# Setup of a two-network graph kernel: the table of projected rows goes first, with four buffers and stores from SyncE, and VectorE's flag and key work is cut up between its bias additions

### What does this kernel compute?

```python
# network 0: messages from node rows and edge features, mean per target node
h = jnp.concatenate([x[dst], edge_attr_64], axis=1)         # 128 + 64 features
h = jax.nn.relu(h @ W1a + b1a) @ W1b + b1b
agg = jax.ops.segment_sum(h, src, num_segments=n) / jnp.maximum(cnt, 1.0)[:, None]
z = jax.nn.relu(jnp.concatenate([x, agg], axis=1) @ W2a + b2a) @ W2b + b2b
x = layernorm(x + z)
# network 1: three normalised graph convolutions with self loops
h = jax.nn.relu(x @ lin0_w + lin0_b)
for l in range(3):
    agg = jax.ops.segment_sum((h @ conv_w[l])[src] * norm[:, None], dst, num_segments=n) + conv_b[l]
    h = jax.nn.relu((agg - bn_mean[l]) * jax.lax.rsqrt(bn_var[l] + 1e-5) * bn_gamma[l] + bn_beta[l])
x = layernorm(x + h @ lin1_w + lin1_b)
```

### What was edited?

`xc`, `pr` and the PSUM tiles get four buffers instead of two. SyncE alternates: load of chunk k, then store of chunk k - 3; the loop on ScalarE's queue that stored the table is gone. VectorE starts with the bias additions, and the flag, key and index work is cut into functions that are called after the bias addition of a given slot; the bodies of these functions are the same statements as before. The clear of `degree[:, ZEROS:]` moves from VectorE to GpSimd, between two pieces of zeros. SyncE's `from_row` stores come behind the last table store.

```diff
@@ -40,6 +40,8 @@
 GROUPS = [range(q, min(q + 3, TILES)) for q in range(0, TILES, 3)]
 ZEROS = 1536
 EARLY = 4
+DEEP = 4
+SLOTS = 25
 RING = 4
 MARGIN = 2
 NODES_A = 8
@@ -217,7 +219,7 @@
         def sb(name, shape, dt=F32):
             return ctx.enter_context(nc.sbuf_tensor(name, shape, dt))
 
-        xc, pr = sb("xc", [P, 2, CHUNK]), sb("pr", [P, 2, QUARTERS, FEATURES])
+        xc, pr = sb("xc", [P, DEEP, CHUNK]), sb("pr", [P, DEEP, QUARTERS, FEATURES])
         whole_index, short_index = sb("whole_index", [P, 2, EDGES], I32), sb("short_index", [P, 2, EDGES], I16)
         EDGE_TILES = SUPERS * TILES
         dst_c, next_c = sb("dst_all", [P, SUPERS, TILES], I32), sb("dst_next", [P, SUPERS, TILES], I32)
@@ -238,11 +240,11 @@
         chunk_end, after = sb("chunk_end", [P, NCHUNK]), sb("after", [P, NCHUNK], I32)
         short = sb("short", [P, NCHUNK])
         worst, worse = sb("worst", [P, 4]), sb("worse", [P, 2])
-        ps = [ctx.enter_context(nc.psum_tensor(f"ps{b}", [P, QUARTERS, FEATURES], F32)) for b in range(2)]
+        ps = [ctx.enter_context(nc.psum_tensor(f"ps{b}", [P, QUARTERS, FEATURES], F32)) for b in range(DEEP)]
         sem = lambda name: ctx.enter_context(nc.semaphore(name))
         weights_in, rest_in = sem("weights_in"), sem("rest_in")
-        x_in = [sem(f"x_in{b}") for b in range(2)]
-        stored = [sem(f"p_stored{b}") for b in range(2)]
+        x_in = [sem(f"x_in{b}") for b in range(DEEP)]
+        stored = [sem(f"p_stored{b}") for b in range(DEEP)]
         index_in, shortened, index_stored = sem("whole_index_in"), sem("shortened"), sem("index_stored")
         from_moved, span_in = sem("from_moved"), sem("span_in")
         dst_in, steps, reduced = sem("dst_all_in"), sem("wide_steps"), sem("wide_reduced")
@@ -257,17 +259,25 @@
         def _(sp):
             sp.dma_start(w1x[:, :], ins["W1a"][0:FEATURES, :]).then_inc(weights_in, 16)
             sp.dma_start(b1a_r[:, :], ins["b1a"].rearrange("(a n) -> a n", a=1).to_broadcast([P, FEATURES])).then_inc(weights_in, 16)
-            for b in range(2):
+            for b in range(DEEP):
                 sp.sem_inc(stored[b], 16)
-            for c in range(NCHUNK):
-                sp.wait_ge(multiplied, c + 1)
-                sp.dma_start(xc[:, c % 2, :], ins["xT"][:, c * CHUNK:(c + 1) * CHUNK]).then_inc(x_in[c % 2], 16)
+            for k in range(NCHUNK + DEEP - 1):
+                if k < NCHUNK:
+                    sp.wait_ge(multiplied, k + 1)
+                    sp.dma_start(xc[:, k % DEEP, :], ins["xT"][:, k * CHUNK:(k + 1) * CHUNK]).then_inc(x_in[k % DEEP], 16)
+                c = k - (DEEP - 1)
+                if c >= 0:
+                    sp.wait_ge(biased, c + 1 + DEEP)
+                    sp.dma_start(p_table[c * CHUNK:(c + 1) * CHUNK, :].rearrange("(q p) n -> p q n", p=P),
+                                 pr[:, c % DEEP, :, :]).then_inc(stored[c % DEEP], 16)
             sp.wait_ge(steps, FROM_READY)
             for g in range(SETS):
                 sp.dma_start(from_row[:, g * LANES:(g + 1) * LANES].rearrange("a p -> p a"), last_i[0:LANES, g:g + 1]).then_inc(from_moved, 16)
             sp.wait_ge(from_moved, 16 * SETS)
             sp.dma_start(t["from_i"][:, :], from_row).then_inc(from_moved, 16)
             sp.wait_ge(from_moved, 16 * SETS + 16)
+            for b in range(DEEP):
+                sp.wait_ge(stored[b], 16 * ((NCHUNK + DEEP - 1 - b) // DEEP + 1))
 
         @block.gpsimd
         def _(pool):
@@ -301,19 +311,21 @@
             for j, (table, at, width) in enumerate(pieces):
 
                 if j > EARLY:
-                    pool.wait_ge(multiplied, 2 + (j - EARLY) * NCHUNK // (len(pieces) - EARLY))
+                    pool.wait_ge(multiplied, DEEP + (j - EARLY) * NCHUNK // (len(pieces) - EARLY))
                 pool.dma_start(table.rearrange("(p a) c -> p (a c)", p=P)[:, at:at + width], degree[:, 0:width]).then_inc(zeroed, 16)
+                if j == min(2 * EARLY, len(pieces) - 1):
+                    nc.gpsimd.memset(degree[:, ZEROS:], 0.0)
             pool.wait_ge(steps, ALL_STEPS)
             nc.gpsimd.partition_all_reduce(most[:, :], beyond[:, :], P, bass.bass_isa.ReduceOp.max).then_inc(reduced, 1)
             pool.wait_ge(zeroed, 16 * len(pieces))
 
         @block.tensor
         def _(pe):
-            pe.sem_inc(multiplied, 2)
+            pe.sem_inc(multiplied, DEEP)
             pe.wait_ge(weights_in, 32)
             for c in range(NCHUNK):
-                b = c % 2
-                pe.wait_ge(x_in[b], (c // 2 + 1) * 16)
+                b = c % DEEP
+                pe.wait_ge(x_in[b], (c // DEEP + 1) * 16)
                 pe.wait_ge(biased, c + 1)
                 for q in range(QUARTERS):
                     last = nc.tensor.matmul(ps[b][:, q, :], xc[:, b, q * P:(q + 1) * P], w1x[:, :], start=True, stop=True)
@@ -330,87 +342,133 @@
         @block.vector
             nc.vector.memset(degree[:, 0:ZEROS], 0.0).then_inc(cleared, 1)
-            dve.sem_inc(biased, 2)
+            dve.sem_inc(biased, DEEP)
...
-            nc.vector.memset(degree[:, ZEROS:], 0.0)
...
-            dve.wait_ge(weights_in, 32)
-            for c in range(NCHUNK):
-                b = c % 2
-                dve.wait_ge(multiplied, c + 3)
-                dve.wait_ge(stored[b], (c // 2 + 1) * 16)
...
+            def subtract_firsts():
+                dve.wait_ge(dst_in, 96)
+                dve.wait_ge(made, MADE)
...
+            def fold_norms():
+                conv_b, gamma, beta, mean, var = (t["cols"][:, 2 + LAYERS * j:2 + LAYERS * (j + 1)] for j in range(5))
+                dve.wait_ge(bn, 1)
...
+            def add_bias(c):
+                b = c % DEEP
+                dve.wait_ge(multiplied, c + 1 + DEEP)
+                dve.wait_ge(stored[b], (c // DEEP + 1) * 16)
                 nc.vector.tensor_tensor(pr[:, b, :, :], ps[b][:, :, :],
                                         b1a_r[:, :].unsqueeze(1).to_broadcast([P, QUARTERS, FEATURES]),
                                         ALU.add).then_inc(biased, 1)
+
+            dve.wait_ge(weights_in, 32)
+            for slot in range(max(NCHUNK, SLOTS)):
+                if slot < NCHUNK:
+                    add_bias(slot)
+                if slot == 3:
+                    shorten(0)
+                if slot == 4:
+                    subtract_firsts()
+                if slot == 5:
+                    take_bits()
+                if slot == 6:
+                    place_edges()
+                if slot == 8:
+                    make_keys()
+                if 10 <= slot < 14:
+                    for g in range(2 * SETS):
+                        if g * 4 // (2 * SETS) == slot - 10:
+                            pass_tiles(g)
+                if slot == 14:
+                    find_tiles()
+                if slot == 15:
+                    find_ends()
+                if slot == 16:
+                    judge()
+                if slot == 17 and len(rounds) > 1:
+                    shorten(1)
+                if slot == 20:
+                    fold_norms()
             dve.wait_ge(reduced, 1)
             nc.vector.tensor_scalar(t["wide"][:, :], most[:, 0:1], 0.0, None, ALU.is_gt)
             nc.vector.tensor_scalar(t["astray"][:, :], most[:, 1:2], 0.0, None, ALU.is_gt)
@@ -442,18 +500,11 @@
             act.wait_ge(made, MADE)
             nc.scalar.activation(t["bn_t"][:, :], t["cols"][:, 2 + 4 * LAYERS:2 + 5 * LAYERS], ACT.Sqrt,
                                  bias=t["eps"][:, 0:1]).then_inc(bn, 1)
-            for c in range(NCHUNK):
-                b = c % 2
-                act.wait_ge(biased, c + 3)
-                act.dma_start(p_table[c * CHUNK:(c + 1) * CHUNK, :].rearrange("(q p) n -> p q n", p=P),
-                              pr[:, b, :, :]).then_inc(stored[b], 16)
             act.wait_ge(turned, 1)
             nc.scalar.activation(turned_w[:, :, :], ps_w[:, :, :], ACT.Copy).then_inc(copied, 1)
             act.wait_ge(joined, 1)
             nc.scalar.activation(t["w1g"][:, :], ps_w[:, 0, :], ACT.Copy)
             nc.scalar.activation(t["b1g_r"][:, :], ps_w[:, 1, :], ACT.Copy)
-            for b in range(2):
-                act.wait_ge(stored[b], 16 * ((NCHUNK + 1 - b) // 2 + 1))
             act.wait_ge(index_stored, 16 * len(rounds))
 
 
```

More of the change, by code:

```diff
@@ L332, in _ @@
             nc.vector.memset(degree[:, 0:ZEROS], 0.0).then_inc(cleared, 1)
-            dve.sem_inc(biased, 2)
-            dve.wait_ge(dst_in, 96)
-            dve.wait_ge(made, MADE)
-            firsts = t["first"][:, :].unsqueeze(2).to_broadcast([P, SUPERS, TILES])
+            dve.sem_inc(biased, DEEP)
             flat_src, flat_dst = t["src_all"][:, :], dst_c[:, :, :].rearrange("p n t -> p (n t)")
-            nc.vector.tensor_tensor(place[:, :, :], dst_c[:, :, :], firsts, ALU.subtract).then_inc(steps, 1)
@@ L340, in _ @@
[L340 to L362, removed]
+            def subtract_firsts():
+                dve.wait_ge(dst_in, 96)
```

(79 more changed lines are left out.)

### What does the profiler show before the change?

How to read it: one execution, slowest core, us unless ns; L and a number is a source line. 1 busy time by engine, 2 the same in 40 slices (tenths; PEclk the granted TensorE clock), 3 DMA queues, 4 the chain that set the end, 5 groups by cost and what they waited for, 6 DMA issues and landing times. The chain is left out here.

```text
span 6285.4 us, 92174 instructions
## 1 busy us (share of the span) xinstructions
PE 4929.5 (78%) x27196; PEld 3362.2 (53%) x27196; DVE 3578.7 (57%) x11841; ACT 1261.8 (20%) x2610; POOL 4651.0 (74%) x3769
## 2 busy tenths in 40 slices
PE   2677767777777777777747799999799998798987
PEld 2555555555555555555534465555455555455555
DVE  4677778777777777777748433334333334233334
ACT  0122223323333333333325200001000001000002
POOL 1688888888888888888864477777577777577776
PEclk8899999989988898988979899999899999899998
DMA  7666666677677777777769656666565655565654
GB/s 263 115 104 116 111 121 124 123 132 126 125 133 135 140 133 140 135 133 135 143 126 281 218 202 204 204 199 205 171 210 196 206 196 189 177 212 193 205 193 146
DMA packets 758305, 1039.97 MB, mean 165 GB/s; under 512 B 113695, under 2 KB 641056, under 8 KB 736365
## 3 DMA queue, kind: packets, MB, share of 16 engines
q1 hardware_dynamic: 256308, 564.47, 28.0%
q0 software_dynamic: 296896, 265.75, 27.8%
q10 hardware_dynamic: 204666, 204.34, 9.9%
HBM read 731.49 MB, written 302.73 MB: 165 GB/s over the span
## 5 line engine op out<-in xcount | busy, mean ns | idle before, releaser
L803 POOL DMA_INDIRECT sums<-total,target x1568 | 2520.4, 1607 | 531.3 <-issue 306.3
L1238 POOL DMA_INDIRECT c_rows<-g_table,src_all x2064 | 1994.3, 966 | 768.5 <-issue 669.2
L1389 PE MATMUL c_dense<-c_a_part,c_t_part 128*128 128x512 bf16 x7056 | 1565.8, 382 | 54.5 <-issue 28.0
L696 PE MATMUL ps_a<-key_at,low_at 128*128 128x448 bf16 x3962 | 876.7, 369 | 607.3 <-ACT a_out L753 343.3
L1389 PEld LDWEIGHTS c_dense<-c_a_part,c_t_part 128*128 128x128 bf16 x7056 | 695.4, 99 | 882.9 <-issue 90.0
L1378 PE MATMUL c_ps<-c_pick,c_rows 128*128 128x192 f32 x4128 | 795.6, 352 | 185.5 <-DMA c_rows<-g_table,src_all 185.5
L696 PEld LDWEIGHTS ps_a<-key_at,low_at 128*128 128x128 bf16 x3962 | 377.3, 105 | 1053.0 <-issue 474.3
L1378 PEld LDWEIGHTS c_ps<-c_pick,c_rows 128*128 128x128 f32 x4128 | 759.5, 209 | 237.6 <-DMA c_rows<-g_table,src_all 201.1
L665 PE MATMUL ps_rows<-mixed_w,mixed 128*128 128x128 f32 x3136 | 658.9, 294 | 178.5 <-DVE pick L584 178.4
L625 DVE TENSOR_SCALAR key_at<-iota_k,key_all 128x784 bf16<-128x784 f16 x1981 | 749.7, 435 | 0.0
L1275 DVE TENSOR_TENSOR acc<-acc,c_dense 128x512 f32<-128x512 f32 x168 | 115.6, 688 | 1051.4 <-PE c_dense L1389 1051.4
(11 more groups left out here) (177 smaller groups left out, 3717.6 us busy)
## 6 DMA issues: line engine op xcount, KB each, us to landing
c_a_part<-a_matrix SPq DMA_DIRECT2D x168, 1792.0 KB
index_b<-index SPq DMA_DIRECT2D x196, 512.0 KB
a_matrix<-a_out ACTq DMA_DIRECT2D x64, 1568.0 KB
mixed<-in_attrT SPq DMA_DIRECT2D x196, 256.0 KB
c_rows<-g_table,src_all POOLq DMA_INDIRECT x2064
c_t_part<-t_table SPq DMA_DIRECT2D x21, 1344.0 KB, 12.8
part<-sums SPq DMA_DIRECT2D x100, 258.0 KB, 6.2
sums<-total,target POOLq DMA_INDIRECT x1568
```

The costliest lines, as they stand in the source:

```text
L696: last = nc.tensor.matmul(ps_a[g][:, :, :].rearrange("p a w -> p (a w)"), low_at[:, j % 2, q, :], key_at[:, j % 2, q, bank[0] * plan.part: ...
L803: pool.indirect_dma_start(sums[k], bass.IndirectOffsetOnAxis(ap=target[:, b, q:q + 1], axis=0), total[:, b, q, :], None, compute_op=ALU.ad ...
L1238: pool.indirect_dma_start(rows[:, m % RING, q, :], None, g_tables[layer % 2], bass.IndirectOffsetOnAxis(ap=src_all[:, at], axis=0)).then_i ...
L1389: last = nc.tensor.matmul(ps_d[U % 2][:, :].rearrange("f (k d) -> f k d", d=NODES_A), t_part[:, G % 2, h, piece * FEATURES:(piece + 1) * F ...
```

### How fast was the old version?

| what | value |
|---|---|
| time, median of 3 (lowest to highest) | 6287.5 us (6266.62 to 6289.41) |
| the profiled execution, its own time | 6287.31 us |
| its span in the profile | 6285.4 us |
| busy: PE, DVE, ACT, POOL | 78%, 57%, 20%, 74% of the span |
| mean granted TensorE clock | 0.915 |
| setup, up to SyncE's first issue of the message pass | 183.74 us |
| bias additions of setup: DVE, 25, busy / idle before, on the table's stores | 17.2 us / 77.6 us |
| SyncE in setup: longest wait for the `from_row` stores to land | 13.3 us |

### Faster or slower?

The edit saved 0.62% of the run time.

The changed kernel takes 6241.09 us (median of 8, 6233.14 to 6257.3), the kernel before beside it 6280.83 us (median of 8). The ratio is 0.9938, interval 0.9926 to 0.9951: 39.7 us less by the medians. The profiled execution took 6233.14 us, its span is 6231.1 us.

The account below looks back on a forecast made before the run. Setup was taken as bound by transfers once VectorE's work lies over them: 118 + 3 (start) + 8 (thin stretches) + 14 (tail) = 143 us against 183.74 us, 41 us saved, so 6246 us, range 6220 to 6274 us.

Parts of the forecast that it names:

- faster by over 0.5%: Whole kernel: the outcome class given a chance of 0.79, against 0.18 for within 0.5% and 0.03 for slower.
- That setup time comes straight off the end: Setup, the first 183.74 us: whatever shortens it shortens the kernel as much, since nothing of the message pass starts earlier.
- The transfers as the limit, 46 MB at 389 GB/s, 118 us: Setup: about 46 MB at 389 GB/s takes 118 us, and VectorE's own work, some 60 us, fits under that.
- VectorE's wait of 11.69 us for a table store: Setup from 83 us on: the bias addition's wait, cited with 389 GB/s for transfers being the limit there.
- The tail of 14 us: End of setup: about 14 us, as SyncE sends from_row only after the last table store; that round trip was 13.3 us.
- The 8 us of thin stretches: Setup: about 8 us of thin queues, from GpSimd clearing instead of issuing and VectorE at slot 20 awaiting late weights.
- 3 and 8 us: Setup: 3 us added for the start and about 8 us for stretches in which the queues run thin.
- The strongest way to the other side: Setup: GpSimd's clear and the late weights each stall the load, bias and store chain 20 us or more; 6290 us.

### Why was the prediction right, and where one of its terms was not?

It forecast 6246 us and a setup of 143 us; measured were 6241.09 us and 141.27 us. The forecast was "faster by over 0.5%", and 0.62% was measured, with an interval of 0.49% to 0.74%.

**The main cause is the order of VectorE's work.** Before, flags and keys kept VectorE until 83 us while the DMA engines ran dry (321 and 272 GB/s in the first two stretches of 20 us, 0 GB/s from 40 to 60 us); then the transfers were the limit while VectorE was nearly idle. Laid over each other the two halves take 141.27 us instead of 183.74 us. Both directions of the test show it: with the new order but two buffers and the table stores on ScalarE's queue (and with the clear on GpSimd, and ScalarE's index and weight transfers between its table stores) setup ended at 149.81 us and the kernel took 0.9951 of the time before (0.9936 to 0.9965); with four buffers, SyncE's stores and the clear on GpSimd but the keys first, setup ended at 182.28 us and the ratio was 1.0 (0.9988 to 1.0012). So 33.9 of the 42.5 us come without the four buffers and without SyncE's stores. Neither the clear on GpSimd nor the place of ScalarE's transfers was tried by itself; with the keys first the clear on GpSimd brought no gain, it held VectorE up for 7.5 us.

**That setup time comes straight off the end** held: the stretch behind setup up to the store of `dinv_row` took 3059.3 us before and 3058.3 us after.

**The transfers as the limit, 46 MB at 389 GB/s, 118 us,** held: by the rates of its stretches the changed kernel moved 46.5 MB up to 140 us, and VectorE's work, 57.63 us busy up to there, lay under them. One reading behind this step was wrong, though. The forecast took VectorE's wait of 11.69 us for a table store, at the end of the old setup, as a sign of transfers at 389 GB/s. It lies in a stretch (166 to 181 us) in which only 92 GB/s moved, behind the `from_row` stores; over the whole loop the waits for table stores were 77.6 us in 20, 3.9 us each.

**The tail of 14 us** measured 12.0 us, from SyncE's `from_row` issue at 129.25 us to the barrier, but it is made up differently, and that it came so near is partly luck. The forecast carried over the 13.3 us that SyncE waited for these stores before; that wait was in the stretch of 92 GB/s. With the traffic gone it was 7.0 us; issuing the stores, reading `from_i` back and the barrier make up the rest.

**The 8 us of thin stretches** was about the right size and had the wrong reasons. Up to 129.25 us the changed kernel moved 46.05 MB (217 GB/s up to 10 us, 368 GB/s from there on), which at 389 GB/s takes 118.4 us; so start and thin stretches cost 10.9 us, by this estimate, where the forecast had 3 and 8 us. It was put down to GpSimd clearing instead of issuing and to VectorE waiting, behind the bias addition of chunk 20, for weights that are loaded late. The clear took 9.50 us from 22.15 us on, and 20 to 40 us moved 415 GB/s around it: no loss while it ran. VectorE did wait, 16.76 us; but with that step moved behind the last bias addition setup ended at 140.41 us, only 0.9 us earlier. The thinner stretches of the changed kernel are 40 to 60 us (321 GB/s) and 100 to 120 us (326 GB/s, share 0.96). In the first, GpSimd issued no zeros from 36.92 to 49.34 us: it waited 11.89 us for TensorE, and TensorE 10.35 us for a chunk whose load had been issued at 18.11 us and had not landed. In the second, SyncE's queue took 11.44 us to issue one load at 104.47 us, while ScalarE's queue issued the weights; what exactly holds an issue that long was not isolated.

**What the prediction left out is that four buffers and SyncE's stores depend on each other.** With the new order and SyncE's stores but two buffers, setup ended at 162.75 us, and SyncE waited 116.5 us for bias additions instead of 43.3 us: loads stood behind stores that waited for VectorE. With the stores back on ScalarE's queue two buffers gave 149.81 us and four gave 149.28 us. That is 0.5 us, but not the worth of depth alone, since with four buffers the `from_row` stores went out at 106.22 us instead of 130.93 us, into full traffic. Together, four buffers and SyncE's stores gave the last 8 us of the gain (149.28 to 141.27 us, one profile each; the ratios of whole kernels, 0.9947 and 0.9938, overlap in their intervals); where those come from is only partly shown (below). The strongest way to the other side, a stall of 20 us or more at the clear and at the weights, did not come about: the clear ran beside 415 GB/s, and the wait for the weights was worth 0.9 us. The clear can cost, though, by holding VectorE up: 7.5 us with the keys first.

### What carries over to other kernels?

When one stage has a stretch in which an engine works and nothing is moved, and another in which transfers are the limit and that engine idles, look for the time in laying them over each other. Here that was worth 33.9 us of a setup of 183.74 us, without more buffers and with one clear moved to GpSimd. If loads and dependent stores share an issuing queue, a load stands behind a store that waits for the engine between them, and the buffer count decides how old that store is: 162.75 us with two, 141.27 us with four. On separate queues two buffers ended setup within 0.5 us of four. Small stores need a place of their own: at the end of the stage they cost a round trip of 12 us, in the middle of full traffic setup ended 5.2 us later still. Work moved to GpSimd can hold VectorE up; look at what VectorE does beside it.

### What did the runs show of the hardware that was not expected?

**Four stores of 0.5 KB slowed everything beside them.** Each `from_row` store writes 128 values of 4 bytes from 128 partitions. With only their place moved into full traffic, the DMA engines stayed busy and the rate fell: 171 GB/s at a share of 1.09 from 106 to 116 us. In a finer window, 110 to 116 us, 43 GB/s, most of the time in the packets of the zero stores:

```profile
DMA packets 145, 0.26 MB, mean 43 GB/s; under 512 B 67, under 2 KB 103, under 8 KB 145
...
q0 software_dynamic: 36, 0.20, 76.1%
q10 hardware_dynamic: 31, 0.05, 15.7%
q1 hardware_dynamic: 78, 0.01, 1.0%
```

q0 is the queue of the zero stores. Its 36 packets filled 76.1% of the time of 16 engines over 6 us, 2.0 us each (0.761 x 16 x 6 / 36). In the changed kernel, from 10 to 129 us, 4913 packets of this queue filled 55.6%, 0.2 us each, at about the same size (26.60 MB / 4913, 0.20 MB / 36). The kernel before has the same sight, with no weights under way: it issues `from_row` from 161.21 us, and the next stretch moves 92 GB/s at a share of 0.79.

```profile
160.00:166.00 6.00, 2.85 (x12) 2.29 (x11) 1.14 (x2) 0.00 (x0) 0.73 (x2) 0.50 1.06 399
166.00:181.00 15.00, 2.48 (x10) 2.10 (x10) 1.75 (x5) 0.00 (x0) 0.72 (x2) 0.50 0.79 92
```

The kernel with ScalarE's stores and four buffers, which issues `from_row` at 106.22 us because SyncE's loads run ahead, moved 181 GB/s at a share of 1.04 from 110 to 137 us. So part of what SyncE's stores bring may be that they push `from_row` behind the traffic; that was not tried by itself. The Trainium skill, "DMA: Bandwidth & Descriptors", section "Specifications", says that transfers under 512 B make the DMA engine read, modify and write; a high share at a low rate agrees with such writes being dear, but no run here shows why the packets of other queues take 2 us beside them.

**VectorE was held up beside GpSimd's clear, in one kind of instruction.** With the keys first, a TENSOR_SCALAR over 128x196 that takes 0.26 us took 7.78 us, up to the end of the clear. With two buffers and SyncE's stores, the TENSOR_SCALAR that turns indices to 16 bits took 5.64 us from 38.08 us on, beside the clear of 33.12 to 42.62 us, against 1.23 us. TENSOR_TENSOR was not held: with the keys first the one at 22.61 us took 1.78 us beside the clear (1.79 us in the kernel before), and in the changed kernel the bias addition at 24.10 us took its usual 0.69 us. There the first TENSOR_SCALAR starts at 31.94 us, behind the clear. No run here shows why the two kinds differ.

**Issuing takes long when the queues are full.** A chunk load on SyncE's queue took 11.44 us to issue at 104.47 us and 8.98 us at 24.04 us, against 2.33 us for the first four together.
